# Two attention stages on one core: the batch loop written out, and a new order of the work in all engines

## The diff under test

The hardware loop goes: all 16 batches are written out in every engine's program. In TensorE's list, rb1 moves from quarter 0 to 1, V0 from 1 to 0, rb0 from 2 to 3 and PM ahead of V1. ScalarE takes the exponentials in single chunks: A's eviction stands behind the first chunk of quarter 1 and q0's behind the second, S comes ahead of q1's eviction, y0's eviction ahead of the last chunk. VectorE's order follows: V0 directly behind the first part of the normalisation, the products with the reciprocals behind the maxima, the mask rows ahead of the output's first half, PM ahead of V1. At the end, the last batch's first half is taken ahead of the normalisation of the one before it, with statistics of its own.

```diff
--- before.py
+++ after.py
@@ -29,12 +29,12 @@
 ACT = mybir.ActivationFunctionType
 AX_X = mybir.AxisListType.X
 
-PLACE = {0: ["M", "k0", "k1", "rb1"], 1: ["A", "q0", "S", "q1", "V0"], 2: ["QA", "wo0", "rb0", "V1", "PM"],
-         3: ["y0", "wo1", "y1"]}
+PLACE = {0: ["M", "k0", "k1", "V0"], 1: ["A", "rb1", "q0", "S", "q1"], 2: ["QA", "wo0", "PM", "V1"],
+         3: ["y0", "rb0", "wo1", "y1"]}
 ORDER = [name for s in range(NQ) for name in PLACE[s]]
 BACK = ["rb1", "wo0", "wo1"]
 FIRST_BODY = [name for name in ORDER if name not in BACK]
-LAST_BODY = ["rb1", "wo0", "rb0", "wo1"]
+LAST_BODY = [name for name in ORDER if name in BACK + ["rb0"]]
 END = ["wo0", "rb1", "wo1"]
 START_FRONT = ["k0", "k1", "q0", "M", "q1", "A", "V0", "S", "V1", "QA", "PM", "y0", "y1"]
 USES = len(ORDER)
@@ -117,7 +117,7 @@
         Odh, Odl = sb("Odh", [C, 2, HALF], F32R), sb("Odl", [C, 2, HALF], F32R)
         R = sb("R", [C, T])
         maskb = sb("maskb", [C, T])
-        stats = sb("stats", [C, 2, 6])
+        stats, last_stats = sb("stats", [C, 2, 6]), sb("last_stats", [C, 2, 6])
         mv = sb("mv", [C, 2])
         ve = sb("ve", [C, 1])
         rstd = sb("rstd", [C, 1])
@@ -155,6 +155,7 @@
         od_high, od_split = sem("od_high"), sem("od_split")
         added = sem("added")
         stats_done, aggr_done, ve_done, rstd_done = sem("stats_done"), sem("aggr_done"), sem("ve_done"), sem("rstd_done")
+        last_stats_done = sem("last_stats_done")
         normed = sem("normed")
         stored = sem("stored")
 
@@ -227,16 +228,11 @@
         def nxt(at):
             return (at.par + 1) % 2
 
-        def batches(eng, body):
+        def batches(body):
 
             body(START)
-            body(At(0, 0))
-            body(At(0, 1))
-            with eng.Fori(1, B // 2 - 1) as i:
-                body(At(i, 0))
-                body(At(i, 1))
-            body(At(B // 2 - 1, 0))
-            body(At(B // 2 - 1, 1))
+            for b in range(B):
+                body(At(b // 2, b % 2))
             body(None)
 
         def has_front(at):
@@ -353,7 +349,7 @@
                 if back:
                     evicted(sp, at, "wo1")
                     load_mask(at.b())
-            batches(sp, body)
+            batches(body)
             sp.wait_ge(stored, 16 * B)
 
         @block.gpsimd
@@ -425,7 +421,7 @@
                 if more and has_front(following(at)):
                     split_g(pool, following(at), 0)
 
-            batches(pool, body)
+            batches(body)
 
         @block.scalar
         def _(act):
@@ -495,11 +491,12 @@
                 past(act, od_split, at, 2, -1, j + 1)
                 nc.scalar.copy(On[:, j], PVb[:]).then_inc(raw_out, 1)
 
-            def exps(at, s, half):
+            def exps(at, s, *chunks):
                 n = NQ * at.par + s
-                past(act, sc_ready, at, 2 * NQ, 0, 2 * s + 2)
-                past(act, pv_done, at, NQ, 0, s - 1)
-                for c in (2 * half, 2 * half + 1):
+                if chunks[0] == 0:
+                    past(act, sc_ready, at, 2 * NQ, 0, 2 * s + 2)
+                    past(act, pv_done, at, NQ, 0, s - 1)
+                for c in chunks:
                     j = NC * at.par + CQ * s + c
                     col = nb[:, 2 * NC * at.i + j:2 * NC * at.i + j + 1] if at.fixed() else nb[:, bass.ds(at.i * (2 * NC) + j, 1)]
                     nc.scalar.activation(PT[:, n % 2, c].rearrange("p (r a) q -> p r (a q)", r=RG), SC[:, :, C * c:C * c + C],
@@ -523,37 +520,39 @@
                 more, back = has_front(at), not at.first(-1)
                 if back:
                     raw(before(at), 1)
-                exps(at, 0, 0)
-                exps(at, 0, 1)
+                exps(at, 0, 0, 1, 2, 3)
                 if more:
                     front(at, "M")
                     evict_k(at, 0)
                     evict_k(at, 1)
-                if more:
                     narrow_k(at, 0)
                     narrow_k(at, 1)
                 exps(at, 1, 0)
                 if more:
                     front(at, "A")
+                exps(at, 1, 1)
+                if more:
                     evict_q(at, 0)
-                exps(at, 1, 1)
-                if more:
+                exps(at, 1, 2, 3)
+                if more:
+                    front(at, "S")
                     evict_q(at, 1)
-                    front(at, "S")
                     narrow_q(at, 0)
+                raw(at, 0)
+                if more:
                     narrow_q(at, 1)
-                raw(at, 0)
                 exps(at, 2, 0)
                 if more:
                     front(at, "QA")
-                exps(at, 2, 1)
-                exps(at, 3, 0)
-                exps(at, 3, 1)
+                exps(at, 2, 1, 2, 3)
+                exps(at, 3, 0, 1, 2)
                 if more:
                     front(at, "y0")
+                exps(at, 3, 3)
+                if more:
                     front(at, "y1")
 
-            batches(act, body)
+            batches(body)
 
         @block.vector
         def _(dve):
@@ -585,7 +584,7 @@
                         evicted(dve, at, f"wo{j}")
                         nc.vector.tensor_tensor(dst[:, cols], dst[:, cols], Y[:, nxt(at), cols], ALU.add).then_inc(added, 1)
                         dve.wait_ge(added, 2 * (B - 1) + j + 1)
-                        nc.vector.bn_stats(stats[:, j, :], dst[:, cols]).then_inc(stats_done, 1)
+                        nc.vector.bn_stats(last_stats[:, j, :], dst[:, cols]).then_inc(last_stats_done, 1)
 
             def tail(at, j):
                 if j == 0:
@@ -597,9 +596,13 @@
                     past(dve, added, at, 2, 0, 0)
                     for j in range(2):
                         nc.vector.bn_stats(stats[:, j, :], R[:, HALF * j:HALF * j + HALF]).then_inc(stats_done, 1)
-                past(dve, stats_done, at, 2, 0, 0)
+                if at is LAST:
+                    dve.wait_ge(last_stats_done, 2)
+                    past(dve, normed, at, 1, -1, 0)
+                else:
+                    past(dve, stats_done, at, 2, 0, 0)
                 nc.vector.memset(carrier[:], 0.0)
-                nc.vector.bn_aggr(mv[:], stats[:].rearrange("p a s -> p (a s)")).then_inc(aggr_done, 1)
+                nc.vector.bn_aggr(mv[:], (last_stats if at is LAST else stats)[:].rearrange("p a s -> p (a s)")).then_inc(aggr_done, 1)
 
             def scale_out(at):
                 past(dve, rstd_done, at, 1, 0, 0)
@@ -701,10 +704,11 @@
                     return
                 if at is None:
                     recips(before(LAST), 1)
+                    masked(LAST, last_R, 0)
+                    normalise(before(LAST), 1, LAST)
                     norm(before(LAST))
-                    normalise(before(LAST), 1, LAST)
+                    masked(LAST, last_R, 1)
                     scale_out(before(LAST))
-                    masked(LAST, last_R, 0, 1)
                     norm(LAST)
                     scale_out(LAST)
                     return
@@ -712,31 +716,30 @@
                 if back:
                     recips(before(at), 1)
                 maxima(at, 1)
-                if back:
-                    normalise(before(at), 1, at)
-                if more:
-                    mask_rows(at)
                 if not at.first(-2):
                     norm(before(at))
-                if back:
-                    high_od(before(at), 1, at)
+                if more:
+                    front(at, "V0")
                 if not at.first(-2):
                     scale_out(before(at))
                 maxima(at, 2)
+                if back:
+                    normalise(before(at), 1, at)
                 if more:
                     front(at, "S")
+                if back:
+                    high_od(before(at), 1, at)
+                if more:
                     front(at, "turn")
-                    front(at, "V0")
                 recips(at, 0)
                 maxima(at, 3)
+                if more:
+                    mask_rows(at)
                 if back:
                     tail(at, 0)
-                normalise(at, 0, at)
-                if more:
+                if more:
+                    front(at, "PM")
                     front(at, "V1")
-                    front(at, "PM")
-                if not is_last(at):
-                    high_od(at, 0, at)
                 if is_b(at, 0):
                     dve.wait_ge(wo_in, 16)
                     nc.vector.tensor_copy(WOh[:], WO[:]).then_inc(wo_high, 1)
@@ -744,12 +747,15 @@
                     nc.vector.tensor_tensor(WOl[:], WO[:], as32(WOh[:]), ALU.subtract).then_inc(wo_rest, 1)
                 if more:
                     maxima(following(at), 0)
+                normalise(at, 0, at)
+                if not is_last(at):
+                    high_od(at, 0, at)
                 if back:
                     tail(at, 1)
                 if more and has_front(following(at)):
```

(36 more changed lines are left out.)

## The computation

```python
# first stage, per batch; rgb = x.T, geo = g.T, d = 16
def xca(q, k, v):
    attn = softmax(einsum('bhni,bhnj->bhij', q, k) * d ** -0.5)
    return einsum('bhnd,bhde->bhne', v, attn)
res_p2r = xca(rgb @ wq_rgb.T, geo @ wk_point.T, geo @ wv_point.T) @ proj_p2r.T
res_r2p = xca(geo @ wq_point.T, rgb @ wk_rgb.T, rgb @ wv_rgb.T) @ proj_r2p.T
y = (rgb + res_p2r).T + (geo + res_r2p).T
# second stage: q, k, v are three projections of g (W_in, b_in), chunks of 64 tokens
scores = einsum('bnqhd,bnkhd->bnhqk', qh, kh) / sqrt(16) + where(mask_k > 0, 0, -1e9)
out = einsum('bnhqk,bnkhd->bnqhd', softmax(scores), vh)
out = (out @ W_out.T + b_out).T * masks + y
result = (out - mean(out, tokens)) * rsqrt(var(out, tokens) + 1e-5)
```

## Baseline

| what | value |
| --- | --- |
| time, median of 3 runs | 549.94 us (548.39 to 551.16) |
| the profiled execution: time, span | 547.12 us, 545.2 us |
| busy in the span: TensorE / its weight loads | 466.7 / 348.5 us |
| busy in the span: VectorE, GpSimd, ScalarE | 346.1, 272.2, 240.3 us |
| granted TensorE clock, mean | 0.94 |
| chain that ended last: TensorE, issue, VectorE, ScalarE | 70%, 12%, 9%, 6% |
| instruction queue: packets, MB | 81, 1.33 |

### Profiler output for the unedited kernel

The page is one execution under the profiler, slowest core; times in us unless marked ns, Lnnn a source line. Parts: engine busy times, 40 slices in busy tenths (PEclk is TensorE's granted clock), DMA queues, the critical chain, the costliest instruction groups (busy, mean ns, idle before and its releaser), DMA issues.

```text
span 545.2 us, 21436 instructions
## 1 busy us (share of the span) xinstructions
PE 466.7 (86%) x8602; PEld 348.5 (64%) x8602; DVE 346.1 (63%) x637; ACT 240.3 (44%) x578; POOL 272.2 (50%) x261
## 2 busy tenths in 40 slices
PE   3689999999789996899968999689995999999981
PEld 1567777776577774677747777477773777777650
DVE  6526666877728686286862768628685386768666
ACT  2336554537235462354623546235552355555340
POOL 8042646474715646156461564624655246565561
PEclk9979999999969999699996999979998799999996
DMA  7455434454523545235452354424534245343222
GB/s 264 115 170 119 149 68 144 124 139 141 147 85 90 159 125 139 76 88 155 130 141 81 89 154 129 139 81 98 192 88 132 81 101 193 85 131 84 57 70 87
DMA packets 23097, 66.02 MB, mean 121 GB/s; under 512 B 5792, under 2 KB 6176, under 8 KB 23008
## 3 DMA queue, kind: packets, MB, share of 16 engines
q1 hardware_dynamic: 23008, 64.63, 41.0%
HBM read 43.63 MB, written 8.39 MB: 95 GB/s over the span
## 4 chain that ended last, share of the span: by engine, by line
PE 70%; issue 12%; DVE 9%; ACT 6%; DMA 1%; ACTq 0%; DVEq 0%; POOL 0%; SPq 0%; POOLq 0%
PE sc L858 12%; PE misc L775 6%; PE sc L866 6%; PE pv L880 6%; PE misc L801 5%; PE misc L813 5%; PE dn L891 5%; PE misc L760 5%; PE misc L762 4%; PE misc L761 4%; PE mx L848 3%; PE mx L844 2%; ACT ks L459 2%; DVE Vz L649 2%; DVE R L582 2%
## 5 line engine op out<-in xcount | busy, mean ns | idle before, releaser
L377 POOL TENSOR_TENSOR mex<-nmx,i2b 128x512 bf16<-128x512 bf16 x128 | 131.2, 1046 | 198.0 <-DVE nmx L658 159.0
L505 ACT ACTIVATE PT<-sc,nb 128x256 f32<-128x256 f32 x256 | 103.9, 476 | 198.8 <-PE sc L866 198.8
L658 DVE TENSOR_REDUCE nmx<-mx 128x8 bf16<-128x512 f32 x128 | 82.1, 683 | 50.2 <-PE mx L848 49.9
L858 PE MATMUL sc<-Qz,ks 64*64 64x128 f32 x2048 | 78.3, 287 | 30.6 <-issue 30.6
L858 PEld LDWEIGHTS sc<-Qz,ks 64*64 64x64 f32 x2048 | 60.2, 139 | 46.0 <-issue 46.0
L649 DVE TENSOR_TENSOR Vz<-misc,bv 64x512 f32<-64x512 f32 x64 | 43.5, 680 | 14.2 <-PE misc L813 13.7
L675 DVE TENSOR_TENSOR On<-On,misc 128x512 f32<-128x512 f32 x32 | 21.8, 681 | 42.5 <-PE misc L900 42.5
L880 PE MATMUL pv<-PT,Vz 128*32 128x64 f32 x2048 | 42.7, 222 | 2.8 <-ACT PT L505 2.8
L384 POOL TENSOR_TENSOR R<-R,Y 128x512 f32<-128x512 f32 x30 | 44.0, 1467 | 1.7 <-DVE R L582 1.7
L880 PEld LDWEIGHTS pv<-PT,Vz 128*32 128x32 f32 x2048 | 31.8, 109 | 20.1 <-issue 12.4
L664 DVE RECIPROCAL rc<-dn 128x128 f32<-128x128 f32 x32 | 30.7, 958 | 19.5 <-PE dn L891 19.1
(11 more groups left out here) (103 smaller groups left out, 870.9 us busy)
## 6 DMA issues: line engine op xcount, KB each, us to landing
G<-g_in SPq DMA_DIRECT2D x16, 512.0 KB, 3.8
XT<-xT_in SPq DMA_DIRECT2D x16, 512.0 KB
GT<-gT_in SPq DMA_DIRECT2D x16, 512.0 KB
X<-x_in SPq DMA_DIRECT2D x16, 512.0 KB, 4.9
Qz<-qs SPq DMA_DIRECT2D x128, 64.0 KB, 2.4
maskb<-mask_in SPq DMA_DIRECT2D x16, 512.0 KB, 4.3
y_out<-R SPq DMA_DIRECT2D x15, 512.0 KB, 2.7
Kz<-kb SPq DMA_DIRECT2D x128, 32.0 KB, 2.3
```

What stands on the lines that cost most here:

```text
L377: nc.gpsimd.tensor_tensor(mex[:, n % 2, r], nmx[:, n % 2, r, :, None].to_broadcast([C, 2 * HR, CH]), i2b[:, None, :].to_broadcast([C, 2 * ...
L505: nc.scalar.activation(PT[:, n % 2, c].rearrange("p (r a) q -> p r (a q)", r=RG), SC[:, :, C * c:C * c + C], ACT.Exp, bias=col).then_inc(e ...
L658: nc.vector.tensor_reduce(nmx[:, n % 2, r, :], MX[r][:].rearrange("p (h k) -> p h k", k=CH), AX_X, ALU.max, negate=True).then_inc(mx_taken, 1)
L858: pe.matmul(SC[o, r, C * c:C * c + C], ks[k, par, tokens(s, c)], slots(Qz[par][k, :, tokens(s, c)], e), start=(c == 0), stop=False, skip_g ...
```

## Forecast, written ahead of the run

TensorE was taken to bound the kernel, with the chain of waits over it. Writing out the loop takes 549.9 us to 502 (48 off), the order 15 more to about 487, the end perhaps one: 486 us, range 475 to 500.

## On the chip

Slower: a run takes 7.5% more time than it did.

The changed kernel took 590.62 us (median of 4 runs, 587.78 to 592.12) against 549.16 us for the kernel before: a ratio of 1.0746, interval 1.0686 to 1.0806. It is slower by 41 us where 64 us less were forecast.

What follows compares the result with a forecast made beforehand.

Steps and rivals of the forecast that it cites:

- The price of the loop: TensorE at the loop's five back edges: 9.63 us each, the wait plus slow products after it; writing out saves 48 us.
- The rival on the other side: Strongest way to slower: the wait belongs to fetching new code, recurring at 4.66 us in 16 batches, about 576 us; slower 0.02.
- give some back: On VectorE, the mask rows moved ahead of the output half lose some of the order's gain; no separate size given.
- The order's gain: Straight batches: evictions take 1.83 us of TensorE's chain; the new order saves 1.0 us per batch, 15 us over fifteen.
- The end: Last batch: its first half is masked earlier, which gives perhaps one more us, to 486 us.

## Review

### Why the prediction was wrong

**The main cause.** VectorE's instruction that builds the mask rows (0.8 us) was moved behind the last maxima of the batch. The load of the next mask rows waits for it, and that wait stands in the middle of the program of SyncE, which issues all the transfers (the DMA queue), ahead of the store of a result and of the copies of K. The queue stood in it for 183.1 us in place of 30.7 in the kernel before. So the store landed late, VectorE's eviction of the output's first half waited for the store, and the product V1 on TensorE for that eviction (48.6 us in 14 batches); K's copies landed late, and TensorE's sums of the exponentials waited for them (19.4 us). With the mask rows put back in their old place the changed kernel took 491.5 us, 99.1 less. With the mask rows left late, and only the wait and the load moved to the end of the queue's program, it took 495.35 us. The move alone, added to the kernel with only the loop written out, raised 496.1 us to 587.7 (one run).

On queues in general, the Trainium skill ("DMA: Bandwidth & Descriptors", in the section "Anatomy of one DMA", written for the path through GpSimd) says that a wait on a semaphore happens on the issuing sequencer before dispatch, not in the DMA engines. The trace agrees for SyncE: while its program waited for the mask rows up to 13.6 us, it issued neither the store nor the copies behind them, though these did not depend on the rows.

**Where the 99 us lie.** TensorE's two waits are 48.6 + 19.4 = 68.0 us. Another 22.4 us is TensorE's busy time, 466.9 us in the changed kernel against 444.5 with the rows put back, for the same work at a lower clock: the mean granted clock was 0.90 against 0.981, and behind a stop of 4 us it was 0.60. A further 10.9 us belong to that work too: they are recorded as idle time ahead of the products of the shift, but half of these products are missing from this trace, and with the rows put back, where none is missing, no such idle time appears. The three make 101.3 us; the spans of the two profiled executions differ by 590.2 - 489.5 = 100.7.

**The price of the loop was right.** The prediction took 9.63 us for each of five back edges of the hardware loop (the jumps back to its start), from the length of a turn of two batches (67.35 us) less two batches that no edge precedes (28.86 us each): 48 us. The loop alone written out saved 51.1 us, 10.2 an edge. That an edge costs more than its wait also held. In the kernel before, behind the edge at 146.75 us, the granted clock was 0.50 for 5 us (the lower level, 1.2 GHz); in this row (stretch, its length, busy time of the engines, granted clock, DMA) it stands third from the end:

```profile
151.00:156.00 5.00, 3.98 (x54) 3.06 (x54) 0.53 (x1) 0.00 (x0) 0.00 (x0) 0.50 0.02 7
```

The Trainium skill ("Runtime: NRT & Kernel Launch", in the section "Instruction fetch mechanics") says that a taken branch whose target isn't in the window of loaded code stalls for its fetch. The trace fits this: ten waits with no data missing, 30.6 us, two at each edge, and none of them with the loop written out. That they are fetches, no run here shows.

**The rival on the other side was the wrong one.** The prediction saw a slower outcome only if the fetch of new code recurred in every batch, about 576 us. The written-out batches ran in 28.6 us each, the straight batches before in 28.86: no such wait. The time came out near that number for another reason.

**The step that failed.** The prediction said that the mask rows, moved ahead of the output half on VectorE, "give some back". It priced the move by VectorE's own queue and left out who else waits for the rows. The diff doesn't touch SyncE's program except for the loop, and the prediction has no term for its waits. They were in sight: in the kernel before the queue waited 30.7 us for these rows, 13 times, so they were already the last thing that it waited for ahead of its row load. And there was little slack behind it. In a straight batch of before the eight copies of K were issued, and the sums that need them ran, at (start, duration, work):

```profile
466.01 5.69 SPq L342 DMA_DIRECT2D Kz<-kb  x8
476.19 0.63 PE dn L891 x16
```

The last copy was issued by 471.70 us. With 2 us to land, as the last copy took in the changed kernel (an estimate), it was there at 473.7, 2.5 us ahead of the sums. The queue's wait for the rows grew from 2.4 us (30.7 / 13) to 13.1 us a time (183.1 / 14), and that could not be hidden.

**The order's gain was over-sized.** The prediction took 1.0 us a batch from 1.83 us of evictions on the chain. With the mask rows back, the new order brought 0.5 us a batch: 14 batches of 28.11 us against 28.61 with the loop alone written out (393.5 against 400.6 us in all). Two reasons show. With the loop alone written out, TensorE was idle for only 28.62 - 27.50 = 1.1 us of a batch, so the 1.83 us were never all to be had. With the new order and the rows put back 28.09 - 27.12 = 0.97 us of it were left; the larger part of the gain, 0.38 us, is less busy time of TensorE, from 27.50 to 27.12, which the prediction did not name and no run here explains. And new evictions took the place of the old ones on the chain. The chain of the kernel with the new order and the rows put back, over one batch:

```profile
206.98 0.70 ACT ks L455
...
212.42 0.34 ACT Asb L470
...
213.81 0.69 ACT qs L440
...
219.78 0.76 DVE R L581
...
226.36 0.59 ACT Y L486
```

K's, A's and the output half's evictions are still there, and those of q0 (0.69) and y0 (0.59) are new.

**The end gave nothing.** The prediction took 1 us off. From the first scores of the last batch to the end, the new order with the rows put back took 34.0 us, against 32.6 with the loop alone. The last batch's first half, now taken early, ran into a new wait in the chain, for the mask's load (that it makes the whole difference, no run tests):

```profile
471.90 0.76 DVE R L581
472.68 3.67 DMA maskb<-mask_in
```

**The sum.** From 547.2 us: 51.1 off for the loop, 4.6 off for the order without the mask rows (496.1 to 491.5; under 1%, but the runs of the two kernels do not overlap), 99.1 on for the mask rows. These are differences between measured kernels, so they end at 590.6 by construction. Without that one move the changed kernel took 491.5 us, inside the forecast range of 475 to 500.

### What to carry to other kernels

When an instruction moves, list everyone who waits for its semaphore, the DMA queue's program above all: one issuing program is a line in which a wait ahead holds up every transfer behind it, also those that need nothing from it. Read the queue's own waits and the time between a transfer's landing and its use before moving a producer later, and place a load that must wait late behind the ones that are urgent. And bound what a new order can take out of waits by the idle time of the bound engine, not by what the chain spends on other engines.

### What the runs showed of the hardware

A back edge of the loop cost 10.2 us, with all five engines in the loop, of which some 6 us was wait (30.6 / 5); behind the edge at 146.75 us TensorE restarted at a granted clock of 0.50. An instruction of 0.8 us, moved by some 12 us within a batch of 28, cost 7.1 us a batch (99.1 / 14). Issuing one of K's copies took SyncE about 0.6 us, so that eight of them make 5 us of the queue's time in every batch, and the last lands 2 us later.
